# Token sums from an activation's accumulator, the gate row inside the out projection's weight, and modulation rows loaded one unit per step

## The edit

Three things are done. The modulation rows of element b are loaded in step b - 6 by SP, after that step's reload of query and key, and POOL waits for its element's rows at the start of every attention preparation; element 0 is loaded ahead of the steps. POOL multiplies the 128x128 out-projection weight by the element's gate row into one of two buffers, once for each attention unit, behind `split()`; the out projection uses that buffer, and DVE's residual becomes one addition where it was a multiplication and an addition. ACT's copy of the turned h2 also writes the sum over tokens with `accum_out`, and DVE's reduction for it is gone; PE waits for ACT's copy in its place.

```diff
--- before.py
+++ after.py
@@ -58,7 +58,6 @@
 U = UA + UF
 SA, CA, GA, SB, CB, GB = range(6)
 LAG = 3
-MOD_ROWS = (0, 1), (1, 4), (4, B)
 GG = B // 2
 RING = 4
 STORES = 2 * len(RUNS)
@@ -79,7 +78,7 @@
     "k out": 12, "x out": 14,
 
     "vx": 1, "divide": 3, "h sums": 4, "h norm": 6, "norm": 7, "x sums": 12, "residual": 13, "sums": 15,
-    "sums join": 15, "token sums": 15,
+    "sums join": 15,
 }
 SLOTS_F = {
     "last quad": 1, "v": 2, "context back": 2, "x turn": 4, "max turn": 6, "hidden 0": 6, "context turn": 7,
@@ -158,6 +157,7 @@
         self.stack = kind(3) if has(3) else None
         self.prep = kind(4) if has(4) else None
         self.ahead = kind(5) if has(5) else None
+        self.mods = kind(6) == 'a' and (phase is not None or 0 <= u + 6)
         self.post = kind(-1) if has(-1) else None
         self.ffn = kind(-2) if has(-2) else None
         self.tail = kind(-3) if has(-3) else None
@@ -241,6 +241,7 @@
         wq = sb("wq", [P, 2, WQC])
         bv = sb("bv", [P, 2, D])
         wp = sb("wp", [P, 2, WPC])
+        woga = sb("woga", [P, 2, D])
         rows = sb("rows", [P, RING, 6, D])
         gw = sb("gw", [P, E])
         gb = sb("gb", [GG, E])
@@ -328,7 +329,7 @@
         s_c = sem("s_c")
         s_w = sem("s_w")
         s_modst = sem("s_modst")
-        s_mod = [sem(f"s_mod{i}") for i in range(len(MOD_ROWS))]
+        s_mod = sem("s_mod")
         s_const = sem("s_const")
         s_cleared = sem("s_cleared")
         s_zero = sem("s_zero")
@@ -366,13 +367,13 @@
         s_cn = sem("s_cn")
         s_cnT = sem("s_cnT")
         s_cnTe = sem("s_cnTe")
+        s_woga = sem("s_woga")
         s_op = sem("s_op")
         s_resid = sem("s_resid")
         s_xh2 = sem("s_xh2")
         s_h2 = sem("s_h2")
         s_xT = sem("s_xT")
         s_xTe = sem("s_xTe")
-        s_hsum = sem("s_hsum")
         s_yres = sem("s_yres")
         s_l1 = sem("s_l1")
         s_relu = sem("s_relu")
@@ -412,12 +413,15 @@
             sp.wait_ge(s_modr, 1)
             sp.dma_start(mod_s, mrows[:].rearrange("b r d -> b (r d)")).then_inc(s_modst, 16)
             sp.wait_ge(s_modst, 16)
-            for i, (lo, hi) in enumerate(MOD_ROWS):
-                for b in range(lo, hi):
-                    sp.dma_start(mod[:, b].rearrange("p r d -> p (r d)"),
-                                 mod_s[b:b + 1, :].broadcast_to([P, 6 * D])).then_inc(s_mod[i], 16)
-                if i == 1:
-                    sp.dma_start(x[:, 4:B], xv[:, 4:B]).then_inc(s_x[1], 16)
+
+            def load_mod(b):
+
+                ge(sp, s_mod, 16 * b)
+                sp.dma_start(mod[:, bass.ds(b, 1)].rearrange("p b r d -> p (b r d)"),
+                             mod_s[bass.ds(b, 1), :].broadcast_to([P, 6 * D])).then_inc(s_mod, 16)
+
+            load_mod(0)
+            sp.dma_start(x[:, 4:B], xv[:, 4:B]).then_inc(s_x[1], 16)
 
             def expert(v):
                 return sp.value_load(prow[0:1, bass.ds(v, 1)], min_val=0, max_val=E - 1)
@@ -482,6 +486,8 @@
                     for which, stack in enumerate((qst, kst)):
                         lanes = qk_s[which, n].rearrange("(r l) i s -> (l i) r s", r=PAIRS)
                         sp.dma_start(stack[(m + 3) % RING][:], lanes).then_inc(s_stack, 16)
+                if f.mods:
+                    load_mod(u + 6)
                 if f.tail == 'f' and f.ts == 1:
                     sp.wait_ge(s_fin, u - 2 - UA)
                     sp.dma_start(ov[:, bass.ds(f.tb, 1)].rearrange("p b t d -> p (b t) d"), y[:]).then_inc(s_y, 16)
@@ -548,10 +554,8 @@
                     g.tensor_tensor(third, rem[:], second, ALU.subtract).then_inc(s_parts, 1)
 
                 if f.prep == 'a':
-                    if isinstance(u, int):
-                        for i, (lo, hi) in enumerate(MOD_ROWS):
-                            if p == lo:
-                                pool.wait_ge(s_mod[i], 16 * (hi - lo))
+                    pool.wait_ge(s_mod, 16 * (p + 1))
+                    alone(pool)
                     if isinstance(u, int) and u == -4:
                         pool.wait_ge(s_w, 80)
                     if isinstance(u, int) and u == 0:
@@ -621,6 +625,11 @@
                     rsqrt("x", p + 2)
                 if f.prep:
                     split()
+                if f.scores == 'a':
+                    ge(pool, s_op, u - 1)
+                    alone(pool)
+                    g.tensor_tensor(woga[:, m % 2], aw[:, 3 * D:4 * D], mod[:, bass.ds(u, 1), GA, :].rearrange("p b d -> p (b d)"),
+                                    ALU.mult).then_inc(s_woga, 1)
                 if f.post:
                     rsqrt("r", w + 1)
             def gate(n):
@@ -712,7 +721,8 @@
 
                         act.wait_ge(s_xT, z + 1)
                         a.activation(h2[:, bass.ds(f.fb, 1)].rearrange("p b t d -> p (b t d)"), h2t[:].rearrange("p t d -> p (t d)"), ACT.Copy)
-                        a.activation(h2T[:, bass.ds(f.fb, 1)].rearrange("p b s -> p (b s)"), ps_f[:, 0:S], ACT.Copy).then_inc(s_xTe, 1)
+                        a.activation(h2T[:, bass.ds(f.fb, 1)].rearrange("p b s -> p (b s)"), ps_f[:, 0:S], ACT.Copy,
+                                     accum_out=hsum[:, bass.ds(f.fb, 1)]).then_inc(s_xTe, 1)
 
             def gate(n):
                 act.wait_ge(s_gtop, n + 1)
@@ -809,7 +819,7 @@
                     if f.post == 'a' and due(f.post, "residual", c):
                         dve.wait_ge(s_op, w + 1)
                         dve.wait_ge(s_z, w + 1)
-                        x2_done = ch.mark(ve.tensor_tensor(x2[:], pv, mod[:, bass.ds(f.wb, 1), GA, :].broadcast_to([P, NT, D]), ALU.mult))
+                        x_done = ch.mark(ve.tensor_tensor(at(x, f.wb), pv, at(x, f.wb), ALU.add))
                     if f.post == 'f' and due(f.post, "residual", c):
                         dve.wait_ge(s_op, w + 1)
                         dve.wait_ge(s_resid, w - UA + 1)
@@ -865,18 +875,11 @@
                                          rden[:].rearrange("p n i -> p n i ()").broadcast_to(shape), ALU.mult).then_inc(s_cn, 1)
                     if due(f.ahead, "x sums", c):
                         join("x", x_sums)
-                    if f.post == 'a' and due(f.post, "residual", c):
-
-                        ch.after(x2_done)
-                        x_done = ch.mark(ve.tensor_tensor(at(x, f.wb), x2[:], at(x, f.wb), ALU.add))
                     if f.post == 'f' and due(f.post, "residual", c):
                         ch.after(x2_done)
                         r_sums = stats("r", x2)
                     if due(f.post, "sums join", c):
                         join("r", r_sums)
-                    if due(f.ffn, "token sums", c):
-                        dve.wait_ge(s_xTe, z + 1)
-                        ve.tensor_reduce(hsum[:, bass.ds(f.fb, 1)], ps_f[:, 0:S], AX.X, ALU.add).then_inc(s_hsum, 1)
 
             def gate(n):
 
@@ -989,7 +992,7 @@
                     if due(f.ffn, "x turn", c):
                         if f.ffn == 'a':
                             pe.wait_ge(s_h2, z + 1)
-                            ge(pe, s_hsum, z)
+                            ge(pe, s_xTe, z)
                             src = h2t
                         else:
                             pe.wait_ge(s_xh2, z + 1)
@@ -1008,7 +1011,8 @@
                     if due(f.post, "out", c):
                         pe.wait_ge(s_cnTe, w + 1)
                         if f.post == 'a':
-                            wo = aw[:, 3 * D:4 * D]
+                            pe.wait_ge(s_woga, w + 1)
+                            wo = woga[:, (m + 1) % 2]
                         else:
                             pe.wait_ge(s_wp, 32 * (w - UA + 1))
                             wo = wp[:, (m + 1) % 2, 0:D]
@@ -1063,7 +1067,7 @@
                             if t == NT - 1:
                                 last.then_inc(s_l2, 1)
             def gate(n):
-                pe.wait_ge(s_hsum, (n + 1) * GG)
+                pe.wait_ge(s_xTe, (n + 1) * GG)
                 pe.wait_ge(s_qk, UA - 1 if n == 0 else UA + 6)
                 te.matmul(ps_m[0:GG, 0:E], hsum[:, n * GG:(n + 1) * GG], gw[:], start=True, stop=True).then_inc(s_glog, 1)
                 pe.wait_ge(s_gdiag, n + 1)
@@ -1075,7 +1079,7 @@
 
 
 POOL_A, POOL_F = 44, 38
-DVE_A, DVE_F = 28, 20
+DVE_A, DVE_F = 24, 20
 
 
 def kernel(**inputs):
```

## The program it belongs to

```python
# x (16, 256, 128); 16 heads of 8; 4 experts, 2 picked for each batch element
mod = (silu(c) @ wmod).reshape(16, 6, 1, 128)
sa, ca, ga, sb, cb, gb = (mod[:, r] for r in range(6))
ga = sign(ga) * maximum(abs(ga), 0.25)        # gb likewise
h = layernorm(x) * (1 + ca) + sa
x = x + ga * attn_block(h)                    # attn_block(h) = h + (attention of layernorm(h)) @ W_out.T + b_out
h = layernorm(x) * (1 + cb) + sb
# the gate logits use the mean of h over its 256 tokens
logits = h.mean(axis=1) @ gate_w.T + gate_b
x = x + gb * sum over the two picked experts of weight * encoder_layer(h)
```

## Where the time went without the edit

| what | value |
|---|---|
| median of 3 runs | 928.3 us (928.22 to 928.79) |
| the profiled execution | 927.94 us, span 926.1 us |
| busy over the span | PE 84%, DVE 77%, ACT 69%, POOL 60% |
| from 150 to 200 us (attention steps) | DVE 46.43, PE 41.48, ACT 38.76, POOL 34.84 us busy of 50 |
| from 300 to 340 us (change of phase) | DVE 32.19, PE 30.81, ACT 27.10, POOL 13.36 us busy of 40 |
| POOL operation on 128x256 f32, on 128x2 f32 | 0.73 us (L562), 0.195 us (L533) |
| first store of unit 0's parts, last of its transfers | 6.33 us to landing; median of all 2.0 us |
| loads of modulation rows | 16 of 384 KB, issued from 13.7 to 27.8 us |

### One profiled run, no edit

The page is one execution under the profiler, slowest core; times in us unless marked ns, Lnnn a source line. Parts: engine busy times, 40 slices in busy tenths (PEclk is TensorE's granted clock), DMA queues, the critical chain, the costliest instruction groups (busy, mean ns, idle before and its releaser), DMA issues.

```text
span 926.1 us, 27217 instructions
## 1 busy us (share of the span) xinstructions
PE 780.1 (84%) x8012; PEld 430.1 (46%) x8012; DVE 715.9 (77%) x1794; ACT 634.8 (69%) x1350; POOL 552.0 (60%) x829
## 2 busy tenths in 40 slices
PE   1378788888878788799999999999999999998973
PEld 0123343343434344455555555655655655554552
DVE  3187999998878789688888888788788788797531
ACT  1216778787767677677877877877877877877740
POOL 4655667676644334356666666666666657655454
PEclk9999999999989999899999999999999999999996
DMA  6943342433433345556656656756656657654210
GB/s 189 318 127 109 115 128 91 138 94 114 125 95 117 116 138 154 175 169 179 197 176 185 206 162 189 208 159 193 200 157 200 197 151 205 191 159 139 87 56 6
DMA packets 189942, 141.55 MB, mean 153 GB/s; under 512 B 9508, under 2 KB 178596, under 8 KB 189876
## 3 DMA queue, kind: packets, MB, share of 16 engines
q1 hardware_dynamic: 187604, 139.43, 50.0%
q10 hardware_dynamic: 2272, 1.31, 0.5%
HBM read 99.50 MB, written 40.42 MB: 151 GB/s over the span
## 4 chain that ended last, share of the span: by engine, by line
POOL 34%; issue 26%; PE 19%; DVE 13%; POOLq 3%; DMA 2%; ACT 2%; SPq 0%; DVEq 0%; ACTq 0%
DVE nmax L824 6%; PE ps_c L925 5%; PE ps_t L951 4%; POOL parts L547 4%; POOL rem L546 4%; POOL z L594 2%; POOL z L593 2%; PE ps_m L1040 2%; POOL resid L613 2%; POOL h2t L587 2%; POOL h2t L588 2%; PE ps_f L1055 2%; POOL rstd_r L540 2%; PE ps_s L955 1%; POOL z L602 1%
## 5 line engine op out<-in xcount | busy, mean ns | idle before, releaser
L824 DVE TENSOR_REDUCE nmax<-ps_s 128x2 f32<-128x512 f32 x768 | 504.7, 681 | 86.5 <-PE ps_s L955 84.3
L651 ACT ACTIVATE prob<-ps_t 128x512 f32<-128x512 f32 x768 | 429.8, 600 | 119.7 <-PE ps_t L951 113.1
L951 PE MATMUL ps_t<-qst,kst 64*128 64x256 bf16 x1536 | 267.2, 276 | 61.9 <-DVE nmax L824 56.4
L955 PE MATMUL ps_s<-kst,qst 64*128 64x256 bf16 x1536 | 274.6, 282 | 9.3 <-DVE nmax L824 5.3
L925 PE MATMUL ps_c<-prob,vx 128*32 128x256 f32 x3072 | 210.3, 392 | 0.0
L951 PEld LDWEIGHTS ps_t<-qst,kst 64*128 64x128 bf16 x1536 | 97.4, 94 | 237.6 <-DVE nmax L824 110.9
L925 PEld LDWEIGHTS ps_c<-prob,vx 128*32 128x32 f32 x3072 | 83.0, 110 | 68.4 <-issue 31.7
L955 PEld LDWEIGHTS ps_s<-kst,qst 64*128 64x128 bf16 x1536 | 96.6, 95 | 24.2 <-DVE nmax L824 14.1
L546 POOL TENSOR_TENSOR rem<-qk,parts 128x512 f32<-128x512 f32 x48 | 55.8, 1162 | 51.9 <-ACT parts L708 51.9
L1055 PE MATMUL ps_f<-y1T,wp 128*128 128x256 f32 x256 | 73.1, 410 | 5.9 <-ACT hid L685 4.6
L533 POOL TENSOR_TENSOR veps_f<-mv_f,epsc 128x2 f32<-128x2 f32 x32 | 6.2, 195 | 114.6 <-DVE mv_f L763 114.6
(11 more groups left out here) (129 smaller groups left out, 1150.9 us busy)
## 6 DMA issues: line engine op xcount, KB each, us to landing
qst<-qk_s SPq DMA_DIRECT2D x48, 512.0 KB, 3.9
kst<-qk_s SPq DMA_DIRECT2D x48, 512.0 KB, 5.1
wp<-wp_d SPq DMA_DIRECT2D x32, 579.0 KB, 4.2
qk_s<-parts SPq DMA_DIRECT2D x96, 192.0 KB, 2.0
qk_s<-parts SPq DMA_DIRECT2D x96, 128.0 KB, 2.0
rows<-row_d SPq DMA_DIRECT2D x32, 384.0 KB, 4.7
wq<-wq_d SPq DMA_DIRECT2D x32, 193.0 KB, 3.0
mod<-mod_s SPq DMA_DIRECT2D x16, 384.0 KB, 7.3
```

Of the source, the lines that this page charges most:

```text
L651: a.activation(prob[:, c % 8], ps_t[c % 2][:], ACT.Exp, scale=SCALE).then_inc(s_exp, 1)
L824: ve.tensor_reduce(nmax[:, (m if c >= LAG else m + 1) % 2, :, j], ps_s[c % 2][:].rearrange("p (t k) -> p t k", t=NT), AX.X, ALU.max, negat ...
L951: scored = te.matmul(ps_t[c % 2][:, t * S:(t + 1) * S], kst[m][rows_o, r, t * P:(t + 1) * P], qst[m][rows_o, r], start=True, stop=True)
L955: last = te.matmul(ps_s[c % 2][:, t * S:(t + 1) * S], qst[i][rows_o, r, t * P:(t + 1) * P], kst[i][rows_o, r], start=True, stop=True)
```

## Expected

The prediction took a loop of waits between POOL and DVE to bound the attention steps, not DVE alone. Its terms, 3 - 3.5 - 0.5 - 0.6 - 0.5 = -2 us, gave 926.3 us, range 921.5 to 932.0.

## On the chip

Change in run time: +0.44%.

The kernel after took 932.4 us (median of 6 runs, 931.59 to 934.22); the kernel before took 928.54 us beside it (median of 6). The ratio is 1.0044, 95% interval 1.0026 to 1.0061: slower by 0.4%, where 926.3 us was forecast. The profiled execution took 931.59 us, its span is 929.8 us.

A forecast was written before the change was run, and what follows sets the result against it.

The forecast's parts named there:

- the return of 3.5 us in the change of phase: Steps of 17.28 us, chain through DVE's residual and PE: removing 0.8 us from DVE gives about 0.5 us in each of 7.
- The loop between POOL and DVE: Attention steps, 16.57 us loop of waits: POOL's added product nets plus 0.35 us in about 9 steps, plus 3 us.
- the 0.1 us for new waits: POOL's loop in the attention steps: waits added with the weight product cost 0.1 us beside its estimated 0.45 us.
- The relief of 0.2 us for rstd_x: Attention steps: rstd_x, 0.94 us while overlapping the removed DVE operation, 0.70 in the first steps, may give back some 0.2 us.
- The gates: At the second gate, token sums no longer queue behind DVE: some 0.5 us saved.
- The start: First store loses its contention with the row loads, but POOL's h is ready only just before the reload lands: minus 0.6 us.
- The two DVE-bound steps: Two steps around 100 us, taken as bound by DVE, give another 0.5 us.
- a case in which the kernel ends slower: Product and waits cost POOL 0.7 us per loop, PE-bound change of phase returns only 1 us: about 932 us; slower 0.28.

## Looking back

### Why the prediction was wrong

**The main cause of the measured outcome.** The kernel got slower because POOL's new product of 0.45 us, the weight times the gate row, stands where POOL has no slack: behind `split()`, which cuts query and key into bf16 parts, and ahead of the next h, the modulated input of a later unit, for which DVE waits. In an undisturbed attention step POOL waits for no other engine from h2t to that h. POOL's rows there, first of the kernel before and then of the kernel after:

```profile
192.40 1.16 POOL L548 TENSOR_TENSOR parts<-rem,parts 128x512 bf16<-128x512 f32 x1
193.52 0.19 POOL L533 TENSOR_TENSOR veps_r<-mv_r,epsc 128x2 f32<-128x2 f32 x1
```

```profile
178.28 1.16 POOL L554 TENSOR_TENSOR parts<-rem,parts 128x512 bf16<-128x512 f32 x1
179.40 0.45 POOL L631 TENSOR_TENSOR woga<-aw,mod 128x128 f32<-128x128 f32 x1
179.81 0.19 POOL L539 TENSOR_TENSOR veps_r<-mv_r,epsc 128x2 f32<-128x2 f32 x1
```

With the product and its shorter residual alone the kernel took 1.0042 times the time before (interval 1.0027 to 1.0057), which is the whole loss of 1.0044. With the whole change in place and only the product moved, in 12 of its 16 units, to where POOL had waited 1.41 us for DVE, it took 0.9977 (0.9962 to 0.9992). The work on every engine is the same with the whole change and with the product moved; only its place differs. The loss arises in two ways, about equal in the attention steps: each step is 0.20 us longer, and there are more stretches in which TensorE's granted clock is halved.

**The step of the prediction that failed.** It is the return of 3.5 us in the change of phase. Nothing came back there, and the six steps of that stretch took 1.40 us more; these 4.9 us are most of the 5.7 us between the forecast change of -2 us and the 3.7 us by which the profiled span grew.

**The loop between POOL and DVE, forecast at plus 3 us: its direction was right, its sum near by luck.** The nine attention steps grew by 3.67 us. The product was put at 0.45 us and took 0.45; the 0.1 us for new waits is not seen, as the product starts with no gap behind `split()`. The relief of 0.2 us for rstd_x, POOL's reciprocal square root for the second normalisation, came too: in the kernel before it takes 0.94 to 0.99 us when DVE's addition of two SBUF tensors (x from x2 and x) starts within 0.04 us of it, and 0.70 us where that starts 0.27 us later or more, or lies elsewhere; in the kernel after, where that addition is gone, it takes 0.70 in every step. The two rows of DVE and POOL in the kernel before:

```profile
139.26 0.98 POOL L537 TENSOR_TENSOR rstd_x<-veps_x,halfc 128x2 f32<-128x2 f32 x1
139.27 0.41 DVE L871 TENSOR_TENSOR x<-x 128x256 f32 x1
```

The Trainium skill, "SBUF — State Buffer", section "SBUF: two separate sides", says that GpSimd and VectorE share a pair of ports as "an exclusive lock, not a bandwidth split", taken by a VectorE operation with two SBUF inputs against a GpSimd operation that reads SBUF, and that "the other fully blocks"; the 0.28 us between 0.98 and 0.70 agree with it in kind, and with the new residual, which reads one input from PSUM, they are not seen. The size is not that of a full block: POOL lost 0.24 to 0.29 us, less than the 0.41 us that DVE's operation took, and the measurement decides.

Net, an undisturbed step grew from 16.54 to 16.74 us, by 0.20 us where the forecast had 0.35; that is 1.4 us over the seven steps from unit 7's h to unit 14's. The other 1.7 us of the 3.05 us measured there are the clock: the kernel after ran three steps with TensorE at half clock for 3 to 4 us, each some 0.75 us longer than the others, the kernel before one such step, 0.57 us longer. This was not in the forecast at all. In each of the three, and in the one before, POOL waits for DVE's statistics ahead of rstd_x, where it waits for nothing in the steps beside them. In the kernel after:

```profile
174.34 0.19 POOL L539 TENSOR_TENSOR veps_x<-mv_x,epsc 128x2 f32<-128x2 f32 x1 [0.68 <-DVE mv_x L773]
```

Both profiles with the product in the loop have three such stretches in the seven steps; the other four, the one with the product moved among them, have one, none, one and one. It isn't noise of one profile: in the 12 executions of the two kernels with the product in the loop, the mean granted clock was never above 0.976, while 19 of 41 executions of the kernel before and of the kernel with the product moved had 0.978 to 0.983. In the kernel before, five executions at 0.981 or more took 927.1 to 928.6 us and eight at 0.973 to 0.976 took 930.6 to 931.8. Why a longer loop brings more such stretches is open; both kernels have PE waits of about 0.86 and 0.34 us for DVE from 1.3 to 2.2 us before a fall, and the kernel after has the same waits in a step without one (at 200.44 us).

**The change of phase, forecast at minus 3.5 us: wrong.** The forecast said that the chain there ran through DVE's residual, so that 0.5 of the 0.8 us taken from DVE would return in each of 7 steps. Nothing returned. A step of 17.28 us was measured before, after, with the product alone, with the accumulated sums alone, with the loads alone and with the product moved. It was not the ordinary step, as the forecast had taken it: two of the six take it, and the other four take 15.0 to 15.9 us, and none of them got shorter by more than 0.1 us in any variant. The freed time became DVE's wait for PE. One step of the kernel before, second residual operation and token sums in their places:

```profile
311.21 0.41 DVE L871 TENSOR_TENSOR x<-x 128x256 f32<-128x256 f32 x1
311.63 0.69 DVE L824 TENSOR_REDUCE nmax<-ps_s 128x2 f32<-128x512 f32 x1
...
313.38 0.39 DVE L879 TENSOR_REDUCE hsum<-ps_f 128x1 f32<-128x256 f32 x1
...
315.24 0.69 DVE L824 TENSOR_REDUCE nmax<-ps_s 128x2 f32<-128x512 f32 x1 [0.27 <-PE ps_s L955]
```

The same reductions, the first and the last nmax of these, in the kernel after:

```profile
315.72 0.69 DVE L834 TENSOR_REDUCE nmax<-ps_s 128x2 f32<-128x512 f32 x1 [0.33 <-PE ps_s L958]
...
319.33 0.69 DVE L834 TENSOR_REDUCE nmax<-ps_s 128x2 f32<-128x512 f32 x1 [0.61 <-PE ps_s L958]
```

The waits grew by 0.33 and 0.34 us, most of what was taken away. PE in turn waits for ACT there: from 295 to 355 us its weight loads for ps_t waited for ACT's prob in both kernels alike. The list of waits before, then after (us in all, times, longest):

```profile
PEld ps_t L951 <- ACT prob L651: 19.7, 37, 1.0
```

```profile
PEld ps_t L954 <- ACT prob L660: 19.5, 35, 1.0
```

That ACT and PE set the 17.28 us is read from these waits; no run made ACT shorter there. What is shown is that taking 0.41 us or 0.39 us from DVE, each alone, left the 17.28 us as they were. The six steps lost 1.40 us instead, 1.1 us of it in one step with a half-clock stretch and 0.3 us in the first of them; both are there with the product alone (1.10 and 0.28 us) and neither with the product moved.

**The gates, forecast at minus 0.5 us for the second of them: right in direction and near in size.** Without DVE's reduction behind other work, the step with the second gate went from 20.10 to 19.41 us; it took 18.86 to 19.62 us in the three kernels with accumulated sums and 20.10 to 20.11 in the three without. The first gate's step took 21.81 to 22.78 us in the three kernels with accumulated sums and 22.82 to 23.82 in the three without, though half-clock stretches lie in it too. With the accumulated sums alone the kernel took 0.9995 (0.9981 to 1.0009), so all of this together is too small to be told from nothing.

**The start, forecast at minus 0.6 us: it came, and was not kept.** The first store, no longer beside the row loads, had all its transfers landed at 35.41 us against 40.50. Of these 5 us little got through: unit 4's h began at 78.33 us against 78.91, and unit 5's at 95.25 against 94.78. In the three kernels with the new loads unit 4's h began at 78.33 to 78.51 us, in the three without at 78.57 to 78.91. With the loads alone the kernel took 1.0007 (0.9994 to 1.0021).

**The two DVE-bound steps, forecast at minus 0.5 us: wrong.** The forecast put them around 100 us, where it took DVE to be the engine that bounds them. The step from unit 4's h to unit 5's went from 15.87 to 16.92 us, and the next from 16.84 to 17.15. In the first, the accumulated sums alone, which change nothing in that step, and the product moved give 16.50 us, so some 0.4 us go with the product behind `split()`; the other 0.6 us are probably the spread of this step between executions, which no run settles.

The forecast also had a case in which the kernel ends slower, at about 932 us: a loop longer by 0.7 us with no relief, and a return of only 1 us from the change of phase. The small return was the right warning, and it was given too little weight. That the time fits too is luck: the relief came, the loop grew by 0.20 us, and the rest was the clock, which the case did not have.

### What to carry to other kernels

Before work is moved from a busy engine to a less busy one, look where in the receiver's list it lands: POOL was busy 60% of the span, and 0.45 us in its unbroken stretch made the kernel 0.4% slower though 0.8 us were taken from DVE, while the same 0.45 us put just ahead of a wait of 1.41 us left it 0.2% faster. An operation that appears on the chain of waits isn't always worth its duration: the next engine may be close behind it, so look at what else the receiving engine waits for in the same slots. And a gain that the trace shows in one place (here rstd_x, 0.28 us) is only cashed when the loop around it isn't refilled.

### What the runs showed of the hardware that was not expected

An ACTIVATE with `accum_out` is followed by a second instruction, which took 0.21 us; DVE's reduction of the same values took 0.39 us. The accumulator read in the kernel after (its row names the tile mod, though the kernel has it write hsum):

```profile
176.62 0.21 ACT L724 ACTIVATION_READ_ACCUMULATOR mod<-ps_f  x1
```

A long half-clock stretch can be free. With the product moved, the granted clock was 0.50 of full speed from 13 to 84 us. From unit 0's h to unit 4's it took 61.19 us, against 61.13 in the kernel after, which had the same loads and full clock there. PE was busy for only about 37 of these 71 us in either kernel, so it had slack there. In the attention steps a stretch of 3 to 4 us cost 0.6 to 0.9 us. So a kernel's mean clock alone does not tell its time.
